# One block of attention products per graph in a software-pipelined two-layer graph kernel

### What does this kernel compute?

```python
# layer 0, weights Wq, Wk, Wv (256x256) and biases
q, k, v = x @ Wq.T + bq, x @ Wk.T + bk, x @ Wv.T + bv
w = adj * exp(q @ k.T)
x = layernorm(x + (w / w.sum(2)) @ v)
# layer 1, 8 heads of 32 features
q, k, v = per_head(x @ Wq.T + bq), per_head(x @ Wk.T + bk), per_head(x @ Wv.T + bv)
scores = (q @ k.T) * 32**-0.5 * (adj + adj)
ctx = softmax(scores) @ v
x = layernorm(x + merge_heads(ctx) @ Wo.T + bo)
```

### What was edited?

The eight heads' products of a graph become one block, run in the next step after `x1T`. The copies to `pT` of a graph wait until the block of the graph before has read them all; the wait of the block takes all eight copies. The semaphore `oT_full` now counts once per graph. The projection `k` waits for `x1T_lo` itself. The order tables of all four engines are rewritten, in the steady steps and in the filling ones; `rows` waits for the bias setup.

```diff
--- before.py
+++ after.py
@@ -54,42 +54,42 @@
 TENSOR_ORDER = """
 scores:0 transpose:0 v1 w
 scores:1 transpose:1
-scores:2 x1T transpose:2 attend_last
-scores:3 q r
+scores:2 transpose:2 x1T attend q
+scores:3 r s0 transpose:3
 scores:4
-scores:5 s0 transpose:3 k v0 transpose:4 transpose:5
-scores:6 y
-scores:7 attend_first transpose:6 a0 transpose:7
+scores:5 k transpose:4
+scores:6 transpose:5 v0 y
+scores:7 transpose:6 a0 transpose:7
 """
 SCALAR_ORDER = """
 copy:0
-exp:0 w copy:1 copy:2 x1T
+exp:0 w copy:1 x1T
 exp:1
 exp:2 q r
-exp:3 p0 oT copy:3 k p0T
-exp:4 copy:4 v0 xT copy:5
-exp:5
-exp:6 copy:6 copy:7
+exp:3 oT copy:2 p0 copy:3 k p0T
+exp:4 v0 xT copy:4 copy:5
+exp:5 copy:6
+exp:6 copy:7
 exp:7
 """
 VECTOR_ORDER = """
-mask:0 copy:0 stats0 v1 norm0 copy:1 rsum
-mask:1 w x1T
-mask:2
-mask:3 copy:2 rows
-mask:4 oT copy:3 q
-mask:5 copy:4 p0m k copy:5
-mask:6 h1 v0 copy:6 stats1
+mask:0 stats0 rsum copy:0 copy:1 v1 norm0 w
+mask:1 x1T
+mask:2 rows
+mask:3 copy:2 oT q
+mask:4 p0m copy:3 copy:4
+mask:5 k
+mask:6 copy:5 copy:6 v0 h1 stats1
 mask:7 copy:7 h0
 """
 GPSIMD_ORDER = """
-neg:0 rstd0 rsum_wide
-neg:1
-neg:2 x1_plus
-neg:3
-neg:4 x_plus oT_lo p0T_lo
+neg:0 rstd0
+neg:1 rsum_wide
+neg:2 x_plus
+neg:3 x1_plus oT_lo
+neg:4
 neg:5
-neg:6 xT_lo rstd1
+neg:6 p0T_lo xT_lo rstd1
 neg:7 norm1
 """
 
@@ -99,22 +99,22 @@
 TENSOR_FILL = {
     -3: "setup:m0 setup:biases",
     -2: "w s0 v0 a0",
-    -1: "w x1T q s0 k v0 setup:out_bias a0",
+    -1: "w setup:out_bias x1T q k s0 v0 a0",
 }
 SCALAR_FILL = {
     -3: "xT setup:m0 setup:wv0",
-    -2: "w p0 xT v0 p0T setup:wq1 setup:wk1",
-    -1: "w setup:wv1 setup:wo1 x1T q p0 k v0 p0T xT",
+    -2: "w xT p0 p0T v0 setup:wq1 setup:wk1",
+    -1: "xT setup:wv1 w x1T setup:wo1 q k p0 p0T v0",
 }
 VECTOR_FILL = {
     -3: "setup:m0 setup:biases setup:wv0",
-    -2: "w rows p0m v0 setup:wq1 setup:wk1 h0",
-    -1: "stats0 norm0 w x1T setup:wv1 setup:wo1 rows q p0m k v0 setup:out_bias h0",
+    -2: "rows w p0m v0 setup:wq1 setup:wk1 h0",
+    -1: "stats0 norm0 w x1T setup:wv1 rows setup:wo1 q k setup:out_bias p0m v0 h0",
 }
 GPSIMD_FILL = {
     -3: "xT_lo",
-    -2: "x_plus p0T_lo xT_lo",
-    -1: "rstd0 x_plus p0T_lo xT_lo",
+    -2: "x_plus xT_lo p0T_lo",
+    -1: "xT_lo rstd0 x_plus p0T_lo",
 }
 TRANSPOSED = ("L0_gnn_Wv_w", "L1_gnn_Wq", "L1_gnn_Wk", "L1_gnn_Wv", "L1_gnn_Wo")
 
@@ -567,22 +567,20 @@
                 transposes(pT_ps[h % 2], probs[h % RING],
                            lambda c: pe.wait_ge(probs_done, g.count(HEADS * C, h * C + c + 1))).then_inc(pT_full, 1)
 
-            def attend(g, group):
-
-
-                last = (group + 1) * PER_GROUP
-                pe.wait_ge(pT_by_act, g.count(n_act, act_pt_before[last]))
-                if last > act_pt_before[last]:
-                    pe.wait_ge(pT_by_dve, g.count(n_dve, last - act_pt_before[last]))
-                if group == 0:
-                    pe.wait_ge(v1_done, g.count())
-                    if (g + (-1)).started:
-                        pe.wait_ge(oT_done, (g + (-1)).count())
-                for k in range(C):
-                    for r in range(PER_GROUP):
-                        h = group * PER_GROUP + r
-                        mm = nc.tensor.matmul(oT_ps[HD * r:HD * r + HD, group, :], v1_sb[g.parity][:, k, h * HD:(h + 1) * HD],
-                                              pT_sb[h][:, k, :], start=(k == 0), stop=(k == C - 1), tile_position=(0, HD * r))
+            def attend(g):
+
+
+                pe.wait_ge(pT_by_act, g.count(n_act))
+                pe.wait_ge(pT_by_dve, g.count(n_dve))
+                pe.wait_ge(v1_done, g.count())
+                if (g + (-1)).started:
+                    pe.wait_ge(oT_done, (g + (-1)).count())
+                for group in range(GROUPS):
+                    for k in range(C):
+                        for r in range(PER_GROUP):
+                            h = group * PER_GROUP + r
+                            mm = nc.tensor.matmul(oT_ps[HD * r:HD * r + HD, group, :], v1_sb[g.parity][:, k, h * HD:(h + 1) * HD],
+                                                  pT_sb[h][:, k, :], start=(k == 0), stop=(k == C - 1), tile_position=(0, HD * r))
                 mm.then_inc(oT_full, 1)
 
             def step(t):
@@ -644,6 +642,7 @@
 
                 def mid_k():
                     wait_setup(pe, mid, "wk1")
+                    pe.wait_ge(x1T_lo_done, mid.count())
                     if tail.started:
                         pe.wait_ge(r_done, tail.count())
                     for a in range(C):
@@ -690,7 +689,7 @@
                 stages = {"v1": (t, heads_v1), "w": (front, front_w), "x1T": (mid, mid_x1T), "r": (tail, tail_r), "q": (mid, mid_q),
                           "s0": (front, front_s0), "k": (mid, mid_k), "v0": (front, front_v0), "y": (tail, tail_y),
                           "a0": (front, front_a0),
-                          "attend_first": (t, lambda: attend(t, 0)), "attend_last": (tail, lambda: attend(tail, 1))}
+                          "attend": (tail, lambda: attend(tail))}
                 for item in order_of(t, TENSOR_ORDER, TENSOR_FILL):
                     name, _, n = item.partition(":")
                     if name == "setup":
@@ -743,6 +742,8 @@
                 if h not in ACT_PT:
                     return
                 act.wait_ge(pT_full, g.count(HEADS, h + 1))
+                if (g + (-1)).started:
+                    act.wait_ge(oT_full, (g + (-1)).count())
                 nc.scalar.copy(pT_sb[h][:], pT_ps[h % 2][:]).then_inc(pT_by_act, 1)
 
             def step(t):
@@ -878,6 +879,8 @@
                 if h in ACT_PT:
                     return
                 dve.wait_ge(pT_full, g.count(HEADS, h + 1))
+                if (g + (-1)).started:
+                    dve.wait_ge(oT_full, (g + (-1)).count())
                 nc.vector.tensor_copy(pT_sb[h][:], pT_ps[h % 2][:]).then_inc(pT_by_dve, 1)
 
             def row_stats(i, g, h, signal):
@@ -902,6 +905,7 @@
                     lo_biased(front, w0_lo, w_ps, w0_hi, w_bias, w_hi_done, w_lo_done)
 
                 def front_rows():
+                    wait_setup(dve, front, "biases")
 
                     dve.wait_ge(x_landed[front.parity], front.count_of_parity())
                     if (front + (-1)).started:
@@ -924,7 +928,7 @@
 
                 def tail_oT():
                     dve.wait_ge(r_done, tail.count())
-                    dve.wait_ge(oT_full, tail.count(GROUPS))
+                    dve.wait_ge(oT_full, tail.count())
                     nc.vector.tensor_tensor(oT_sb[:], oT_ps[:], r_sb[:], ALU.mult).then_inc(oT_done, 1)
 
                 def front_mask():
```

### Where does the old version spend its time?

How to read it: one execution, slowest core, us unless ns; L and a number is a source line. 1 busy time by engine, 2 the same in 40 slices (tenths; PEclk the granted TensorE clock), 3 DMA queues, 4 the chain that set the end, 5 groups by cost and what they waited for, 6 DMA issues and landing times.

```text
span 705.2 us, 22006 instructions
## 1 busy us (share of the span) xinstructions
PE 669.5 (95%) x5916; PEld 611.7 (87%) x5916; DVE 613.0 (87%) x2160; ACT 565.7 (80%) x1677; POOL 388.4 (55%) x778
## 2 busy tenths in 40 slices
PE   6689999999999999999999999999999999999972
PEld 5578899999999999999999999999999999999761
DVE  1558999999999999999999999999999999999861
ACT  2338888988888888888888888988888888888772
POOL 1224555565665555656656556565566566655443
PEclk9789999999999999999999999999999999999997
DMA  7136567766666677666666776666667766665540
GB/s 223 45 83 174 147 165 183 193 162 154 166 162 166 163 188 193 155 159 163 165 163 166 189 193 152 159 166 162 166 164 193 183 158 161 162 165 125 137 118 30
DMA packets 88149, 111.44 MB, mean 158 GB/s; under 512 B 12352, under 2 KB 55360, under 8 KB 88128
## 3 DMA queue, kind: packets, MB, share of 16 engines
q1 hardware_dynamic: 87312, 110.67, 61.3%
q10 hardware_dynamic: 816, 0.53, 0.2%
HBM read 35.66 MB, written 8.39 MB: 62 GB/s over the span
## 4 chain that ended last, share of the span: by engine, by line
PE 90%; DVE 2%; ACT 2%; DMA 2%; issue 1%; SPq 1%; POOL 0%; POOLq 0%; DVEq 0%; ACTq 0%
PE work L513 52%; PE pT_ps L522 15%; PE score_ps L601 9%; PE oT_ps L584 9%; PE work L522 2%; PE work L659 2%; DMA stacks<-parts 1%; SPq L358 1%; DMA wk_sb<-in_L_gnn_Wk_w 1%; PE work L534 1%; DVE masked L874 0%; ACT pT L746 0%; ACT probs L739 0%; DVE wq_lo L839 0%; PE work L548 0%
## 5 line engine op out<-in xcount | busy, mean ns | idle before, releaser
L739 ACT ACTIVATE probs<-masked,neg_max 128x256 f32<-128x256 f32 x512 | 256.3, 504 | 42.4 <-POOL neg_max L442 40.2
L874 DVE CUSTOM_DVE_ANT_0 masked<-score_ps,adj_heads 128x256 f32<-128x256 f32 x512 | 191.3, 415 | 8.2 <-PE score_ps L601 3.5
L522 PE MATMUL pT_ps<-ident,probs 128*128 128x128 f32 x1024 | 150.0, 274 | 2.3 <-ACT pT L746 1.9
L522 PEld LDWEIGHTS pT_ps<-ident,probs 128*128 128x128 f32 x1024 | 115.9, 140 | 16.9 <-issue 13.5
L746 ACT COPY pT<-pT_ps 128x512 f32<-128x512 f32 x192 | 111.1, 580 | 15.8 <-PE pT_ps L522 15.5
L442 POOL TENSOR_SCALAR neg_max<-row_max 128x2 f32<-128x2 f32 x256 | 54.3, 212 | 125.3 <-DVE row_max L874 116.6
L601 PE MATMUL score_ps<-stacks 128*128 128x256 f32 x512 | 110.9, 308 | 3.0 <-DMA stacks<-parts 2.7
L739 ACT ACTIVATION_READ_ACCUMULATOR probs<-masked,neg_max 128x1 f32 x512 | 97.5, 190 | 0.0
L601 PEld LDWEIGHTS score_ps<-stacks 128*128 128x128 f32 x512 | 75.6, 190 | 16.7 <-issue 14.2
L454 POOL TENSOR_TENSOR p0T_lo<-p0m,p0T_hi 128x512 fp32r<-128x512 f32 x32 | 41.3, 1292 | 63.4 <-ACT p0T_hi L806 63.4
L584 PE MATMUL oT_ps<-pT,v 128*32 128x256 f32 x1024 | 69.3, 388 | 1.0 <-ACT pT L746 1.0
(11 more groups left out here) (117 smaller groups left out, 2194.1 us busy)
## 6 DMA issues: line engine op xcount, KB each, us to landing
stacks<-parts SPq DMA_DIRECT2D x512, 128.0 KB, 2.5
xT<-in_xT SPq DMA_DIRECT2D x32, 256.0 KB, 3.5
adj_front<-in_adjT SPq DMA_DIRECT2D x32, 256.0 KB, 3.6
x<-in_x SPq DMA_DIRECT2D x32, 256.0 KB, 4.2
adj_heads<-in_adj SPq DMA_DIRECT2D x32, 256.0 KB, 4.1
out_x<-out SPq DMA_DIRECT2D x32, 256.0 KB, 2.5
wq_sb<-in_L_gnn_Wq_w SPq DMA_DIRECT2D x1, 256.0 KB, 3.5
wk_sb<-in_L_gnn_Wk_w ACTq DMA_DIRECT2D x1, 256.0 KB, 4.2
```

Of the source, the lines that this page charges most:

```text
L522: mm = nc.tensor.transpose(dst[:, a, c * P:(c + 1) * P], src[:, c, a * P:(a + 1) * P], ident[:])
L739: nc.scalar.activation(probs[h % RING][:, c, :], masked[h % RING][:, c, :], ACT.Exp, bias=neg_max[:, h, c:c + 1], scale=SCALE, accum_out=r ...
L874: nc.vector.tensor_tensor_reduce(masked[h % RING][:, c, :], score_ps[h % 2][:, c, :], adj_heads[g.parity][:, c, :], 1.0, LOWEST, ALU.mult, ...
```

### How fast was the old version?

| | value |
|---|---|
| time, median of 3 | 704.51 us (702.89 to 707.78) |
| profiled execution | 707.16 us, span 705.2 us |
| TensorE matmul busy | 669.5 us (95%) |
| TensorE weight load busy | 611.7 us (87%) |
| VectorE busy | 613.0 us (87%) |
| ScalarE busy | 565.7 us (80%) |
| GpSimd busy | 388.4 us (55%) |

### What happened to the run time?

Run time went up by 0.77%.

The changed kernel takes 712.27 us (median of 7 runs, 705.84 to 713.25) against 704.54 us before (7 runs, 702.89 to 708.27). The ratio is 1.0077, with a 95% interval of 1.0049 to 1.0105: slower by about 7.7 us, where 696.7 us had been forecast.

What follows compares the result with a forecast made beforehand. TensorE's queue was taken to bound the kernel; 1.15 - 0.85 = 0.30 us saved per graph, over some 31 graphs 9.3 us, less about 1 us at the end and 0.5 us in the fill, gave 696.7 us, range 692.5 to 704.0.

Steps and rivals of the forecast that it cites:

- TensorE's queue bounds the kernel, and only what shortens it counts: Steady part, 300 to 500 us: TensorE busy 200.00 of 200 us, so only shortening its own sequence counts.
- Taking the small block out saves 1.15 us, and the other block grows by 0.85 us: TensorE's sequence per graph: 1.74 us falls to 0.59 us without the small block; the other block gains 0.85 us.
- No new wait opens in the steady part, and 0.5 us in all is allowed for small ones in the fill: TensorE's steady steps get no new wait; small new waits in the fill cost 0.5 us.
- 0.30 less were forecast: Net saving per graph on TensorE: 1.15 - 0.85 = 0.30 us, over some 31 graphs 9.3 us.
- The way to the other side: Next graph's copies wait for the merged block, costing TensorE about 0.6 us per graph: 714 us; slower by over 1%, chance 0.11.
- The other moves in the tables change neighbours but not the work: Order tables: the remaining moves change only which items are neighbours, not the work; no time was given for them.
- About 1 us is given back at the end: End of the kernel: the last graph's first four heads can no longer go ahead, costing about 1 us.

Runs made afterwards that it cites:

- the kernel with all four edits: Changed kernel with a0 waiting for h1 only in its second half, and ScalarE's copy of head 2, VectorE's k and GpSimd's p0T_lo put sooner: 704.44 us.

### Why was the prediction wrong?

The forecast was 696.7 us, 7.8 us faster than before; the change made the kernel 7.7 us slower.

- *TensorE's queue bounds the kernel, and only what shortens it counts.* TensorE was indeed busy for 200.00 of 200 us in the kernel before. But this does not exclude short waits: its steps alternated between 20.06 and 20.30 us, and in the longer ones the projection `q` waited for its input `x1T_lo`. Nor does it say how nearly the other chains came last. The 16 transfers that fill `stacks` are one such chain: the first of the next graph's scores (`scores:0`) can start about 4.47 us after the first of them is issued, and before the change it started after 4.76 us, 0.29 us later than it had to.
- *Taking the small block out saves 1.15 us, and the other block grows by 0.85 us.* The sizes were right. The stretch of scores and transposes took 1.74 us with the small block in it and takes 0.58 us where nothing holds it, 1.16 us less. The merged block takes 1.86 us to the next start, 0.86 more than one block of before. Without its 0.62 us of waiting the changed kernel's step would be 20.32 - 0.62 = 19.70 us, 0.36 us under the shorter steps of before.
- *No new wait opens in the steady part, and 0.5 us in all is allowed for small ones in the fill.* This is the step that failed. The first block stood between the projection `k` and the next graph's `scores:0`. In that part several chains run beside TensorE, and they did not get shorter by what TensorE's work did. That part fell only from 9.11 to 8.42 us, with 0.62 us of waiting in it (0.29 us for ScalarE's copy of head 2, 0.33 us for `h1`), while the part up to `k` grew from 11.07 to 11.90 us by the products that moved there. Net: 0.14 us more per graph where 0.30 less were forecast.
- *The main cause: the removed block had been the cover of several chains that end almost together, and after the merge the last of them sets the step.* When `a0` no longer waited for `h1` and the transposes no longer for ScalarE's copy, the step was 20.27 us, because `scores:0` then waited for the stack transfers. With VectorE's part of `k` also put sooner it was 20.25 us, because `a0` then waited for GpSimd's `p0T_lo`. Only with that put sooner too did the part from `k` to `scores:0` fall from 8.42 to 7.99 us, the step to 20.05 us and the time to 704.44 us, 8 us below the changed kernel and level with the kernel before (704.86 us beside it). There too the transfers set the start of `scores:0`. The same kernel with VectorE's part of `k` put back stood at 20.27 us and 710.29 us.
- *The way to the other side was named as the copies that wait for the merged block, with 714 us.* The time was near, the mechanism was another: in the steady steps TensorE does not wait ahead of the changed kernel's merged block (`x1T` to the block takes 0.53 us, as the transposes before the block did), and the copy that delayed a transpose stood behind `v0` and `xT` in ScalarE's queue.
- *The other moves in the tables change neighbours but not the work.* True of the work, but wrong as a reason to leave them out: they move the waits. The new orders with two blocks took 719.46 us, the old orders with one block 733.4 us. With the new orders and two blocks, `q` waits for `x1T_lo`, which a block of 1.00 us does not cover; with the old orders and one block, VectorE makes `v0_lo` behind `h1` and `a0` waits for both in a row. The change is one piece, and each half of it rests on the other.
- *About 1 us is given back at the end.* This term was too small: in the two profiled executions the last three intervals and the drain took 3.1 us more, in part at a lower granted clock (0.91 between 660 and 680 us, where it had been 1.00). The filling took 5.0 us less, but between 25 and 45 us the kernel before had run at a granted clock of 0.66 and the changed one at 0.91, so how much of this the change brought is not shown.

What stays open is the filling. The steady steps (3.4 to 3.9 us) and the end (3.1 us) explain 6.5 to 7.0 us of the 7.7. The profiled execution of the changed kernel took 708.48 us, 3.8 us less than the median, and no trace of a 712 us execution was taken. The kernels with the same filling tables had their first `y` anywhere between 77.6 and 81.0 us. Two of them with the same step of 20.27 us took 709.18 us with the first `y` at 77.6 us and 712.81 us with it at 81.0 us. So a shorter filling in the profiled execution is the likely difference, which is not shown. The alternation of 19.90 and 20.19 us in the kernel with all four edits was not followed up either; in the longer steps the block after `x1T` starts 0.3 us later.

### What carries over to other kernels?

A gapless engine is no proof that it alone bounds the loop: before taking work out of its queue, lay beside each stretch the chains that run under it (here `y` to `h1` to `a0`, `k` to transfers to `scores:0`, masks to `p0T_lo`) and ask by how much each ends sooner. As long as those chains stay as they are, the gain is at most the smallest of those margins (0.29 us for the transfers in the kernel before, against 1.15 us of work taken out), and moving work from one side of such a chain to the other can make the loop longer. When one wait has been removed and the time stands still, look for the next one and remove all of them in one experiment before dismissing the first.

### What did the hardware show that was not expected?

A block of products in column tiles has a fixed cost of its own. Two blocks took 2 x 1.00 us to the next item's start, one block of the same 32 records 1.86 us. Taking the small block out saved 1.16 us where its products cost 0.86 us in the other, so a separate block costs about 0.3 us, half of it inside the block and half at its neighbours. The Trainium skill, TensorEngine Tiling (Array Packing), section Key Properties, says that changing the tiling mode drains TensorE; the 0.14 us saved inside the block agrees with that, but no run here separates such a drain from the filling and draining that any block has.

VectorE's product `p0m`, both of whose inputs lie in SBUF, takes 1.573 us (median) before the change, 1.100 us after it and 1.773 us in the old orders with one block:

```profile
L935 DVE TENSOR_TENSOR p0m<-p,adj_front x32: 692/1573/1587, 21.6 to 645.8; 128x512 f32<-128x512 f32 x32
```

```profile
L939 DVE TENSOR_TENSOR p0m<-p,adj_front x32: 689/1100/1102, 18.5 to 643.8; 128x512 f32<-128x512 f32 x32
```

The shortest took 0.69 us. In the steady steps of all three kernels it begins while GpSimd is in `oT_lo`, and ends 0.55 us after GpSimd's instruction does. In the changed kernel:

```profile
399.24 1.29 POOL L477 TENSOR_TENSOR oT_lo<-oT_sb,oT_hi 128x512 fp32r<-128x512 f32 x1 [0.32 <-ACT oT_hi L811]
```

```profile
399.98 1.10 DVE L939 TENSOR_TENSOR p0m<-p,adj_front 128x512 f32<-128x512 f32 x1
```

GpSimd ends at 400.53, VectorE at 401.08; before the change the two ends were 405.04 and 405.59. The Trainium skill, SBUF — State Buffer, section Who interferes with whom, states that a VectorE instruction with two SBUF inputs contends with a GpSimd instruction that reads SBUF; the traces agree, as GpSimd's instruction keeps its 1.29 us and VectorE's is the longer the earlier it begins. Over the whole program the busy time of `p0m` fell from 47.9 to 34.0 us and that of VectorE from 613.0 to 604.2 us, and the kernel was slower all the same.

A transfer among the sixteen that form the stacks (128 KB each) costs its queue 0.64 us to issue (10.24 us for 16), and lands 2.5 us after its issue (median). So the last of the first four lands about 3 x 0.64 + 2.5 = 4.4 us after the first issue, and the scores that need them started 4.47 us after it (median) in the kernels where nothing else held them.
